# Graph network block on one core: the turned chunks' transfers issued by GpSimd, with later small inputs and a shorter warm-up

**Trace summary.** The page is one execution under the profiler, slowest core; times in us unless marked ns, Lnnn a source line. Parts: engine busy times, 40 slices in busy tenths (PEclk is TensorE's granted clock), DMA queues, the critical chain, the costliest instruction groups (busy, mean ns, idle before and its releaser), DMA issues.

```text
span 1740.0 us, 19553 instructions
## 1 busy us (share of the span) xinstructions
PE 1726.8 (99%) x7776; PEld 1404.7 (81%) x7776; DVE 1175.3 (68%) x1227; ACT 990.8 (57%) x1265; POOL 0.2 (0%) x4
## 2 busy tenths in 40 slices
PE   9999999999999999999999999999999999999998
PEld 4487888878888888888888888888888888888887
DVE  6988787776555446555565547554497657899996
ACT  1466765333466457756564446554564446667775
POOL 0000000000000000000000000000000000000000
PEclk9999999999999999999999999999999999999999
DMA  9998987565655456455555647464655657999994
GB/s 388 420 389 335 367 320 260 181 224 206 226 219 195 182 196 261 159 199 214 197 185 208 219 169 266 170 215 172 232 205 218 228 207 294 371 362 354 378 383 175
DMA packets 80074, 441.54 MB, mean 254 GB/s; under 512 B 19824, under 2 KB 24048, under 8 KB 27760
## 3 DMA queue, kind: packets, MB, share of 16 engines
q1 hardware_dynamic: 62336, 434.93, 66.8%
q10 hardware_dynamic: 17648, 5.38, 1.2%
HBM read 436.60 MB, written 3.67 MB: 253 GB/s over the span
## 4 chain that ended last, share of the span: by engine, by line
PE 94%; DVE 3%; DMA 1%; ACT 1%; issue 1%; ACTq 0%; SPq 0%; DVEq 0%
PE ps_main L1251 18%; PE ps_main L1252 18%; PE ps_main L1253 18%; PE ps_part L1251 10%; PE ps_part L1252 10%; PE ps_part L1253 10%; PE ps_rows L1295 4%; PE ps_main L1285 3%; PE ps_h L1289 1%; PE ps_h L1290 1%; PE ps_h L1291 1%; DVE acc L979 1%; ACT pool L821 1%; DMA land<-in_at 1%; DMA first_t<-in_first 1%
## 5 line engine op out<-in xcount | busy, mean ns | idle before, releaser
L1241 DVE TENSOR_TENSOR pool<-land,pool 128x2048 fp32r<-128x2048 f32 x362 | 825.6, 2288 | 411.2 <-ACT pool L821 280.7
L821 ACT CAST pool<-land 128x2048 fp32r<-128x2048 f32 x298 | 568.1, 1911 | 341.6 <-PE ps_part L1253 179.4
L1251 PE MATMUL ps_main<-pool,x_hi 128*128 128x512 f32 x1412 | 555.9, 394 | 2.1 <-DVE pool L1241 2.0
L1252 PE MATMUL ps_main<-pool,x_hi 128*128 128x512 f32 x1412 | 549.7, 389 | 0.0
L1253 PE MATMUL ps_main<-pool,x_lo 128*128 128x512 f32 x1412 | 549.7, 389 | 0.0
L1251 PEld LDWEIGHTS ps_main<-pool,x_hi 128*128 128x128 f32 x1412 | 265.3, 188 | 57.8 <-issue 3.2
L1253 PEld LDWEIGHTS ps_main<-pool,x_lo 128*128 128x128 f32 x1412 | 265.0, 188 | 55.5
L1252 PEld LDWEIGHTS ps_main<-pool,x_hi 128*128 128x128 f32 x1412 | 265.2, 188 | 53.9 <-issue 1.0
L1251 PE MATMUL ps_part<-pool,x_hi 128*128 128x512 f32 x760 | 299.7, 394 | 0.0
L1253 PE MATMUL ps_part<-pool,x_lo 128*128 128x512 f32 x760 | 295.9, 389 | 0.0
L1252 PE MATMUL ps_part<-pool,x_hi 128*128 128x512 f32 x760 | 295.9, 389 | 0.0
(11 more groups left out here) (144 smaller groups left out, 920.6 us busy)
## 6 DMA issues: line engine op xcount, KB each, us to landing
land<-in_at SPq DMA_DIRECT2D x320, 1024.0 KB, 4.9
land<-in_a SPq DMA_DIRECT2D x64, 1024.0 KB, 5.8
land<-in_a_rows SPq DMA_DIRECT2D x24, 1024.0 KB, 8.3
x_res<-in_x SPq DMA_DIRECT2D x7, 256.0 KB, 11.2
out<-h ACTq DMA_DIRECT2D x7, 256.0 KB, 5.9
turned_out<-h ACTq DMA_DIRECT2D x24, 64.0 KB, 2.6
h<-turned_out ACTq DMA_DIRECT2D x6, 256.0 KB, 4.7
land<-in_pieces SPq DMA_DIRECT2D x4, 256.0 KB, 4.4
```

Of the source, the lines that this page charges most:

```text
L821: nc.scalar.copy(pool[:, HI[v], :], loaded(v)).then_inc(act_groups, 1)
L1241: nc.vector.tensor_tensor(pool[:, RAW[v], :], loaded(v), pool[:, HI[v], :].bitcast(F32), ALU.subtract).then_inc(lo_done, 1)
L1251: nc.tensor.matmul(bank[:, :], tile(hi, jt), block_hi, start=t.first and j == 0, stop=False)
L1252: nc.tensor.matmul(bank[:, :], tile(hi, jt), block_lo, start=False, stop=False)
```

**Timings so far.**

| | before |
|---|---|
| median of 3 runs | 1741.59 us |
| profiled execution: time / span | 1742.07 / 1740.0 us |
| TensorE busy | 1726.8 us (99%) |
| VectorE busy | 1175.3 us (68%) |
| ScalarE busy | 990.8 us (57%) |
| GpSimd busy | 0.2 us |
| granted TensorE clock | 0.999 |
| TensorE busy in 300 to 600 us | 297.10 of 300.00 us |
| TensorE busy in 380 to 400 us | 18.44 of 20.00 us |
| TensorE busy in 1700 to 1740 us | 33.57 of 40.00 us |
| warm-up products (14, in 28 records) | 4.84 us, from 1.05 us |
| "spread" writes | 24 issues by ScalarE, 318.0 to 398.7 us, 651 ns median each, 2.6 us to landing |
| "gather" reads | 6 issues by ScalarE, 324.8 to 400.9 us |

**Computes.**

```python
x = _layernorm(x + _L0_gnn_ref(t, x, adj, alpha, W, b))          # relu(inv_deg * (a*A + (1-a)*I) @ x @ W.T + b)
x = _layernorm(x + _L1_gnn_ref(x, adj, W_self, W_neigh))         # x @ W_self + (adj @ x / deg) @ W_neigh
x = _layernorm(x + _L2_gnn_ref(x, v_node_feats, adj, adj, ...))  # three rounds: v = mlp(adj @ u); u = mlp(adj @ v)
x = _layernorm(x + _L3_gnn_ref(x, adj, W_in, W_out))             # (A/deg) @ x @ W_in + (A.T/deg_T) @ x @ W_out
```

**Patch.** The six turned chunks' DMAs move from ScalarE's list to a program of GpSimd's own, and a chunk's spread is 16 writes instead of 4. The planner no longer knows the steps "spread" and "gather": it puts the product "own" at least 19000 ns (TURN) behind the transpose, and a chunk's transpose behind the previous chunk's "own". The small first inputs are loaded after group 4 instead of group 2, and what VectorE makes of them comes later in its list. Groups 2 and 3 are loaded in two halves each, and the warm-up has 10 products. The hunk on ScalarE's `epilogue` (left out here) only adds copies of definitions that a later definition of the same name replaces; the code of "spread" and "gather" stays there and is never put in a list.

```diff
-SPREAD, GATHER = 6000, 4000
+TURN = 19000
...
-BLANKS = 14
+BLANKS = 10
...
-SQUARES = [("DVE", "squares", 690), ("ACT", "spread", 1800), ("ACT", "gather", 450), ("PE", "own", 890)]
+SQUARES = [("DVE", "squares", 690), ("PE", "own", 890)]
...
     def side_ready(self, e, i):
...
-        late = SPREAD if side[i][1] == "gather" else SLACK if side[i][0] == "PE" else 0
-        if side[i][1] == "own" and len(side) > 3:
-            late = GATHER
+        late = TURN if side is SQUARES else SLACK if side[i][0] == "PE" else 0
...
-        waits = {"turn": "turned", "turned": "own", "squares": "gather", "spread": "own", "gather": "own", "own": "sums"}
-        step = waits[side[i][1]]
-        if e == NCH + BY_PE and step == "gather":
-            step = "own"
-        return self.ready((*before, step), GATHER if step == "gather" else 0)
+        waits = {"turn": "turned", "turned": "own", "squares": "own", "own": "sums"}
+        return self.ready((*before, waits[side[i][1]]))
...
-PIECES = {0: 1, 1: 2}
+PIECES = {0: 1, 1: 2, 2: 2, 3: 2}
...
-                if v == len(PIECES):
+                if v == NG // 2:
                     sp.dma_start(first_t[:, :], small_first).then_inc(small_first_in, 16)
...
+        @block.gpsimd
+        def _(gp):
+
+            for k in range(NCH - BY_PE):
+                gp.wait_ge(squares_done, k + 1)
+                if k:
+                    gp.wait_ge(gathered, 16 * k)
+                for a in range(P // SQUARE):
+                    own = slice(a * SQUARE, (a + 1) * SQUARE)
+                    to = turned_out[:, :].rearrange("(b r) (q n) -> r q b n", r=SQUARE, n=P)[:, :, :, own]
+                    of = h3[own, :].rearrange("r (q b c) -> r q b c", q=QT, c=SQUARE)
+                    for q in range(QT):
+                        gp.dma_start(to[:, q], of[:, q]).then_inc(spread, 16)
+                gp.wait_ge(spread, 16 * QT * P // SQUARE * (k + 1))
+                gp.wait_ge(own_done, k + BY_PE)
+                gp.dma_start(h1[:, :], turned_out[:, :]).then_inc(gathered, 16)
...
                     if k:
-                        dve.wait_ge(spread, 16 * P // SQUARE * k)
+                        dve.wait_ge(spread, 16 * QT * P // SQUARE * k)
                     nc.vector.transpose(h3[:, :], chunk(x_res, row)).then_inc(squares_done, 1)
...
-            dve.wait_ge(small_first_in, 16)
-            nc.vector.tensor_scalar(one_less[:, :], alpha_t, -1.0, 1.0, ALU.mult, ALU.add).then_inc(set_up, 1)
-            dve.wait_ge(set_up, 1)
...
                 elif what == "acc":
                     add_rows(which[0])
+                    if which[0] == NG - 2:
+                        dve.wait_ge(small_first_in, 16)
+                        nc.vector.tensor_scalar(one_less[:, :], alpha_t, -1.0, 1.0, ALU.mult, ALU.add).then_inc(set_up, 1)
+                        dve.wait_ge(set_up, 1)
```

More of the change, by code:

```diff
@@ L824, in last_epilogue, with epilogue @@
                 row = NCH - 1
+                if step == "agg":
+                    act.wait_ge(rows_done, LAST)
+                    act.wait_ge(half_sums, 1)
+                    for h, done in enumerate((first_agg, second_copied)):
+                        nc.scalar.copy(half(agg, h), half(main_bank(*CHUNKS[LAST]), h)).then_inc(done, 1)
+                if step == "std":
+                    for h in range(2):
+                        own = slice(h * HT, (h + 1) * HT)
+                        act.wait_ge(half_moments, h + 1)
+                        nc.scalar.activation(std[:, own], moments[:, own, 1], ACT.Sqrt, bias=eps_t[:, :]).then_inc(half_std, 1)
+                if step == "norm":
+                    act.wait_ge(half_rstd, 2)
+                    act.wait_ge(stored[row % 2], 16 * (row // 2))
+                    for q in range(HT):
+                        last = nc.scalar.activation(tile(rows_out[row % 2], q), tile(pre, q), ACT.Identity,
+                                                    bias=shift[:, q:q + 1], scale=rstd[:, q:q + 1])
+                    last.then_inc(first_half_norm, 1)
+                if step == "store":
+                    act.wait_ge(first_half_norm, 1)
+                    act.dma_start(half_out(0), half_rows_out(0)).then_inc(half_stored, 16)
+            def epilogue(e, step):
+                p, row = CHUNKS[e]
+                n = count(MLP_KINDS, e)
+                if e == LAST:
+                    last_epilogue(step)
+                    return
+                if step == "turned":
+                    act.wait_ge(turned, e - NCH + 1)
+                    if e > NCH:
+                        act.wait_ge(own_done, e - NCH)
+                    nc.scalar.copy(h1[:, :], ps_h3[:, :]).then_inc(turn_copied, 1)
                 if step == "agg":
```

**After the run.** Run time went up by 3.1%.

| | before | after |
|---|---|---|
| median | 1741.80 us (4 runs) | 1795.74 us (4 runs, 1793.08 to 1799.01) |
| ratio | | 1.0312 (95% interval 1.0300 to 1.0324) |
| profiled execution: time / span | 1742.07 / 1740.0 us | 1793.08 / 1791.2 us |
| TensorE busy | 1726.8 us | 1739.4 us |
| TensorE idle (span less busy) | 13.2 us | 51.8 us |

What follows compares the result with a forecast made beforehand. The prediction took TensorE, busy 1726.8 of 1740.0 us, to bound the kernel. Its terms summed as 1741.6 - 0.5 (start) - 1.5 (ScalarE freed) + 0.2 (buffers held longer) = 1739.8 us, range 1737.0 to 1748.0 us.

Steps and rivals of the forecast that it cites:

- What bounds the kernel: Whole kernel: TensorE busy 1726.8 of 1740.0 us, no products removed, so only gaps can be won, apart from the warm-up.
- The round trip through GpSimd: Turned chunks: planned 19 us between transpose and product delays the first chunks; buffers held longer cost 0.2 us.
- The room in the stage: Turned chunks' stage: six chunks at about 21 us end near 443, ahead of the last row product at 466.9.
- The way to the other side: Turned chunks: GpSimd at 1.3 us a write ends six chunks at 497, making 1771 us; slower by over 0.2%: 0.20.
- The start, 0.5 us: Kernel start: halving the 1 MB transfer removes the third group's 0.66 us wait, of which 0.5 us is kept.
- the shorter warm-up: Kernel start: four fewer warm-up products end 1.4 us earlier, but the second group's pieces land no sooner, so no gain.
- ScalarE set free, 1.5 us: Turned chunks' stage: GpSimd takes over ScalarE's 4.03 us of issuing that delayed VectorE's subtraction, winning back 1.5 us.

Runs made afterwards that it cites:

- the start's part alone: Kernel before with 10 warm-up products, groups 2 and 3 in halves, first small inputs behind group 4; ScalarE still issuing: 1740.79 us, ratio 0.9998.

**Why the prediction was wrong.**

The prediction was 1739.8 us, a range of 1737.0 to 1748.0 us and 0.20 for slower; measured was 1795.74 us, against 1741.80 us before (ratio 1.0312, 1.0300 to 1.0324). The main cause is that the turned chunks came back to TensorE too late, because GpSimd, with the ring at 512, issues only three of the 16 writes of a chunk before it pauses: with the ring doubled and nothing else changed the kernel took 1752.79 us, so 43 of the 54 us hang on the ring.

- **What bounds the kernel.** The prediction said TensorE, at 99%, with only gaps to be won or lost. This held. The span grew by 51.2 us, and TensorE's idle time by 38.6 us. The prediction also said that the work does not grow, which is true of the work but not of the busy time: that grew by 12.6 us, since behind each of the six waits TensorE's granted clock was 0.50 for 3 to 6 us (products of 0.63 us instead of 0.39). The prediction had no term for what a wait costs behind it.
- **The round trip through GpSimd: the step that failed.** The prediction took the planner's 19 us between transpose and product as what the transfers need, put the whole delay of the turned chunks at 0.2 us, and costed a write by its issue alone. One issue on GpSimd is even cheaper than one on ScalarE (0.55 against 0.65 us), for a quarter of the bytes. What was missing is the pause after every third write, 1.5 us when the DMA engines are nearly idle (share 0.09) and up to 4.9 us behind matrix loads (share 0.76). The 16 writes of the first chunk took 23.7 us and its product came 29.1 us behind the transpose instead of 19. The number in the planner was an assumption of the kernel, not a measurement of this path. TensorE waited at all six products, 40.4 us in all.
- **The room in the stage.** "Six chunks at about 21 us end near 443" counted little beyond the 19 us. The product itself and VectorE's work on the chunk's sums come before the next transpose (3.0 us), and the kernel's own planner, by its fixed costs and with the 19 us, puts the transposes 25.1 us apart and the end of the last product at 462.8 us, against 466.9 us for the stage's last row product before: 4 us of room, not 24. With the ring at 2048, where 14 writes go out in one burst, chunks whose product nobody waited for were 24.6 and 24.9 us apart and all six 26.6 us on average. The last product came at 472 us, and that kernel took 1750.48 us, 9 us above the one before.
- **The way to the other side.** The prediction's strongest rival had the right shape and a low chance (0.20 for slower by over 0.2%). It named GpSimd's time per write, a budget of 25 us a chunk, and 1771 us at 30 us a chunk, with an estimated 1.3 us a write. The first chunk's writes took 1.5 us each on average (23.7 / 16), so the size is near, but by luck: the rival had dearer issues in mind, and measured were cheap issues and pauses. The measured distance from chunk to chunk was 33.5 us (first writes at 318.1 and 351.3 us, ..., 485.8); by the same sum six chunks end at 318 + 6 x 33.5 = 519 us, 52 us behind 467, which makes 1794 us. Moving the product to 32 us behind the transpose did not help (1799.22 us, with the last of these products at 530 us and the chunks 37.5 us apart), so the length of the round trip costs, and TensorE's place for the product does not explain it; places between 19 and 32 us were not run.
- **The start, 0.5 us.** With the start's part alone the kernel took 1740.79 us against 1741.49 (ratio 0.9998, 0.9989 to 1.0007). TensorE was 0.54 us ahead at 37.5 us and only 0.2 us at 39.4 us, since it then waited for VectorE's mix. The term was too large, and cannot be seen in the time. Two steps in it were off: the shorter warm-up ended 0.2 us earlier and not 1.4 us (ten products took 4.64 us where fourteen took 4.84 us; why, no run shows), and the first matrix product did start 0.24 us earlier, where the prediction expected nothing.
- **ScalarE set free, 1.5 us.** TensorE's waits for VectorE's subtraction did fall from 2.0 to 0.5 us. But with the start's part alone, and ScalarE still issuing, they were 0.7 us: the four issues that took 4.03 us in the trace before, one of them 2.06 us, took 2.62 us there. So most of the 1.5 us seems to have been one long issue that the next trace did not show again, and not ScalarE's work as such; there is one trace of each.

Not tried: the same 16 writes issued by ScalarE, and fewer, larger writes on GpSimd. So it is not shown how much of the 9 us that remain with the ring at 2048 comes from the number of writes, and how much from the plan's chain of product, sums and transpose.

**What to carry to other kernels.**

Before moving DMAs to GpSimd, see in a trace how many of them it issues in one burst with the ring that the kernel sets: here three of 16 at 512. Of a longer chain every burst cost a landing, here 1.5 us with the DMA engines nearly idle and up to 4.9 us behind matrix loads. A fixed delay in a planner or a hand-made order says nothing of the path it stands for: look for a trace of that path, or treat it as the widest term. Ask the plan too for the distance between rounds: it is the delay and everything between one product and the next start, here 25 us for a delay of 19. And a wait seen once behind one unusually long issue is not yet a cost that a change can remove.

**What the runs showed of the hardware.**

- GpSimd issued 3, 7 and 14 writes of 16 KB (128 pieces of 128 bytes) in one burst with `dynamic_dma_scratch_size` at 512, 1024 and 2048. An estimate from these three bursts: if every write takes the same share of the ring and only whole writes go in, a write takes more than 136.5 of it (2048 / 15) and at most 146.3 (1024 / 7 and 2048 / 14). What the share consists of stands in no trace.
- After a burst GpSimd went on only about when the burst's last write had landed, though the first had landed long before. With the ring at 1024 the first write landed 1.9 us from the start of its issue at 318.23 us, the seventh, issued at about 321.7 us, 1.7 us from its own, and the eighth write went out at 323.79 us, 5.6 us behind the first. With the ring at 2048 the fourteenth, issued at about 325.4 us, took 4.5 us to land, and the fifteenth went out at 330.41 us. So the ring worked like a batch and not like a sliding window. This is read from the times, not tested by itself.
- The pause in which a burst of three lands was 1.5 us at a DMA share of 0.1, 4.2 us at 0.92 and 4.8 us at 0.59, so the share alone does not give its length.
- After an idle time of 8.17 us TensorE's granted clock was 0.50 for about 6 us, though the engine was busy throughout; 128x512 products took 0.63 us instead of 0.39. Behind the five other waits, of 5.4 to 8.5 us, it was 3 to 5.4 us.
